# Cross-attention value product: one matmul per head in four column groups, in place of one per pair of heads in two

### Which function is being tuned?

```python
def _L0_xattn_ref(Q, K, Wq, bq, Wk, bk, Wv, bv, Wo, bo, g0, b0, g1, b1):
    H = 16
    B, Sq, D = Q.shape            # 8, 64, 256
    dh = D // H                   # 16
    Qp = Q @ Wq + bq
    Kp = K @ Wk + bk              # K is the context, 8 x 1601 x 256
    Vp = Kp @ Wv + bv
    Qh = Qp.reshape(B, Sq, H, dh).transpose(0, 2, 1, 3)
    Kh = Kp.reshape(B, -1, H, dh).transpose(0, 2, 1, 3)
    Vh = Vp.reshape(B, -1, H, dh).transpose(0, 2, 1, 3)
    scores = jnp.einsum('bhqd,bhkd->bhqk', Qh, Kh) / math.sqrt(dh)
    attn = jax.nn.softmax(scores, axis=-1)
    Oh = Qh + jnp.einsum('bhqk,bhkd->bhqd', attn, Vh)
    O = Oh.transpose(0, 2, 1, 3).reshape(B, Sq, D)
    O = _layernorm(O, g0, b0)
    O = O + jax.nn.gelu(O @ Wo + bo, approximate=False)
    O = _layernorm(O, g1, b1)
    return O
...
x = x + _L0_xattn_ref(_layernorm(x, axis=-1), ctx_1024, ...)
x = x + _L0_attn_ref(_layernorm(x, axis=-1), ...)
x = x + _L0_ffn_ref(_layernorm(x, axis=-1), ...)
```

### What does the change do?

The value product issues one matmul per head and key tile (17 weight columns, 64 moving columns), where it issued one per pair of heads (34 and 128). Four heads stand in the four groups of 32 output rows, where two pairs stood at rows 0 and 64; the products of one head's values with the other head's probabilities, which were computed and not used, are gone. The accumulators take 256 columns of the bank, so there is one copy to `osb` in place of two, two transposes in place of four, and the reciprocals and products read 16 rows apiece less spread out. The bank is set to zero once by VectorE, and the setting of `osb` to zero on GpSimd is gone.

```diff
--- before.py
+++ after.py
@@ -178,13 +178,13 @@
         qp = [setup_sb(f"qp{n}", [P, KD, T], BF16) for n in range(3)]
         setup.close()
         vaug = ab("vaug", [P, KT, H, VW])
-        osb = ab("osb", [P, H // 4 * P])
+        osb = ab("osb", [P, H // 4 * SQ])
         prob = ab("prob", [P, RP, CH * P])
         mx = ab("mx", [P, H // 2, NC])
         nm = ab("nm", [P, NPJ])
         nr = ab("nr", [P, NPJ])
         mpt = ab("mpt", [P, NPJ, 4], BF16)
-        rec = ab("rec", [P, H // 4, 2])
+        rec = ab("rec", [P, H // 8, 4])
         attn.close()
 
         o_sb = sb("o_sb", [P, NT, D])
@@ -281,6 +281,7 @@
         s_exp = sem("s_exp")
         s_pv = sem("s_pv")
         s_ocp = sem("s_ocp")
+        s_oz = sem("s_oz")
         s_otr = sem("s_otr")
         s_oev = sem("s_oev")
 
@@ -1108,8 +1109,7 @@
                     batch_queries(0)
                     pool.wait_ge(s_qt, 3)
                     pool.memset(vaug[:, :, :, DH:VW], 1.0).then_inc(s_ones, 1)
-                    pool.memset(osb[:, :], 0.0).then_inc(s_ones, 1)
-                    pool.wait_ge(s_ones, 2)
+                    pool.wait_ge(s_ones, 1)
 
             over_batches(ET.Pool, body)
             tail_pool(pool)
@@ -1193,10 +1193,7 @@
                                        ACT.Copy).then_inc(s_vev, 1)
                     if kind == "a" and n == UB - 1:
                         act.wait_ge(s_pv, i * UB)
-                        for half in range(2):
-                            r = 64 * half
-                            act.activation(osb[r:r + 2 * VW, :], bkO[r:r + 2 * VW, :], ACT.Copy
-                                           ).then_inc(s_ocp, 1)
+                        act.activation(osb[:, :], bkO[:, 0:H // 4 * SQ], ACT.Copy).then_inc(s_ocp, 1)
 
             act.wait_ge(l_wk, 32)
             act.activation(wk2[0][:, :, :], wk_sb[:, :, :], ACT.Copy).then_inc(s_wk1, 1)
@@ -1212,7 +1209,7 @@
             act.activation(wqkT[:, :, :, :].rearrange("p a k q -> p (a k q)"), bank[4][:, 0:2 * KD * QD], ACT.Copy
                            ).then_inc(s_smallc, 1)
             act.activation(b1c[:, :], bank[4][:, P:P + E_ * FT], ACT.Copy).then_inc(s_smallc, 1)
-            act.wait_ge(s_ones, 2)
+            act.wait_ge(s_ones, 1)
             body(0, True, batch_order(True), True)
             with nc.Fori(1, NB - 1, engines=(ET.Activation,)) as i:
                 body(i, False, batch_order(False), True)
@@ -1351,26 +1348,27 @@
                         g, u = divmod(n, UG)
                         if n == 0:
                             pe.wait_ge(s_vev, i * NV + NV)
-                            if not first:
-                                pe.wait_ge(s_ocp, 2 * i)
+                            if first:
+                                pe.wait_ge(s_oz, 1)
+                            else:
+                                pe.wait_ge(s_ocp, i)
                         pe.wait_ge(s_exp, b * UB + n + 1)
                         for j, t, place in unit(u):
-                            jj = g * NPJ + j
-                            r = 64 * (jj % 2)
-                            mm = pe.matmul(bkO[r:r + 2 * VW, (jj // 2) * P:(jj // 2 + 1) * P],
-                                           vaug[0:keys(t), t, 2 * jj:2 * jj + 2, :].rearrange("p h v -> p (h v)"),
-                                           prob[0:keys(t), n % RP, place * P:(place + 1) * P],
-                                           start=(t == 0 and jj < 2), stop=(t == KT - 1),
-                                           skip_group_check=True)
+                            for e in range(2):
+                                h = g * HG + 2 * j + e
+                                r = 32 * (h % 4)
+                                mm = pe.matmul(bkO[r:r + VW, (h // 4) * SQ:(h // 4 + 1) * SQ], vaug[0:keys(t), t, h, :],
+                                               prob[0:keys(t), n % RP, place * P + e * SQ:place * P + (e + 1) * SQ],
+                                               start=(t == 0 and h < 4), stop=(t == KT - 1), skip_group_check=True)
                         mm.then_inc(s_pv, 1)
                     elif kind == "o" and not first:
 
-                        pe.wait_ge(s_ocp, 2 * i)
+                        pe.wait_ge(s_ocp, i)
                         if order is not TAIL_ORDER:
                             pe.wait_ge(s_ctxT[1], i * NC + NC)
                         else:
                             pe.wait_ge(s_mrow, 2 * i)
-                        for blk in range(H // 4):
+                        for blk in range(H // 8):
                             mm = pe.transpose(bank[0][:, blk * P:(blk + 1) * P], osb[:, blk * P:(blk + 1) * P],
                                               ident[:, :])
                         mm.then_inc(s_otr, 1)
@@ -1430,6 +1428,7 @@
 
                 for n in range(2):
                     dve.memset(cxT[n][:, :, SK:SK + 1].bitcast(F32), 0.0).then_inc(s_pad, 1)
+            dve.memset(bkO[:, :], 0.0).then_inc(s_oz, 1)
             def body(i, first, order):
                 for kind, n in order:
                     if kind == "chain":
@@ -1498,18 +1497,18 @@
                     elif kind == "o" and not first:
 
                         dve.wait_ge(s_otr, i)
-                        got = [bank[0][e * SQ:(e + 1) * SQ, :].rearrange("q (k j r) -> q k j r", k=H // 4, j=2)
+                        got = [bank[0][e * SQ:(e + 1) * SQ, 0:H // 8 * P].rearrange("q (k j r) -> q k j r", k=H // 8, j=4)
                                for e in range(2)]
                         for e in range(2):
-                            dve.reciprocal(rec[e * SQ:(e + 1) * SQ, :, :], got[e][:, :, :, e * VW + DH]
+                            dve.reciprocal(rec[e * SQ:(e + 1) * SQ, :, :], got[e][:, :, :, DH]
                                            ).then_inc(s_rec, 1)
                         dve.wait_ge(s_rec, 2 * i)
-                        heads = oall[:, bass.ds(i - 1, 1), :].rearrange("q a (k j e d) -> q (a k) j e d", k=H // 4,
-                                                                        j=2, e=2)
+                        heads = oall[:, bass.ds(i - 1, 1), :].rearrange("q a (k e j d) -> q (a k) e j d", k=H // 8,
+                                                                        e=2, j=4)
                         for e in range(2):
                             mul = dve.tensor_tensor(
-                                heads[:, :, :, e, :], got[e][:, :, :, e * VW:e * VW + DH],
-                                rec[e * SQ:(e + 1) * SQ, :, :].unsqueeze(3).broadcast_to([SQ, H // 4, 2, DH]),
+                                heads[:, :, e, :, :], got[e][:, :, :, 0:DH],
+                                rec[e * SQ:(e + 1) * SQ, :, :].unsqueeze(3).broadcast_to([SQ, H // 8, 4, DH]),
                                 ALU.mult)
                         mul.then_inc(s_oev, 1)
 
@@ -1537,7 +1536,7 @@
             link(dve, dve.tensor_tensor(qtok[:, :, :], qtok[:, :, :],
                                         bkv[:, :].unsqueeze(1).broadcast_to([P, NT, D]), ALU.add))
 
-            dve.wait_ge(s_ones, 2)
+            dve.wait_ge(s_ones, 1)
             over_batches(ET.DVE, lambda i, first: body(i, first, batch_order(first)))
             body(NB, False, TAIL_ORDER)
             tail_dve(dve)
```

### What did one profiled run look like?

The page is one execution under the profiler, slowest core; times in us unless marked ns, Lnnn a source line. Parts: engine busy times, 40 slices in busy tenths (PEclk is TensorE's granted clock), DMA queues, the critical chain, the costliest instruction groups (busy, mean ns, idle before and its releaser), DMA issues.

```text
span 663.9 us, 15319 instructions
## 1 busy us (share of the span) xinstructions
PE 584.1 (88%) x5637; PEld 421.1 (63%) x5637; DVE 333.3 (50%) x736; ACT 273.3 (41%) x530; POOL 100.0 (15%) x137
## 2 busy tenths in 40 slices
PE   3967999989999999999999999999998454499997
PEld 2754767766776777677677667767766323356665
DVE  3554564655465465546646564663661655322221
ACT  2410465355545535644653564465355121022222
POOL 2221013002200300220120022013300100401111
PEclk9966899999999999999999999999999576589999
DMA  9679626834862683586278258606820910278882
GB/s 231 130 216 224 150 69 190 211 81 156 231 157 63 191 216 74 173 222 148 67 197 218 61 173 222 148 0 180 223 58 2 267 50 1 67 229 293 289 293 81
DMA packets 67447, 103.79 MB, mean 156 GB/s; under 512 B 7616, under 2 KB 46257, under 8 KB 67424
## 3 DMA queue, kind: packets, MB, share of 16 engines
q1 hardware_dynamic: 53312, 88.79, 50.0%
q10 hardware_dynamic: 13296, 13.12, 6.8%
q0 software_dynamic: 816, 1.58, 0.7%
HBM read 77.86 MB, written 25.59 MB: 156 GB/s over the span
## 4 chain that ended last, share of the span: by engine, by line
PE 69%; DVE 10%; DMA 7%; issue 5%; ACT 3%; SPq 2%; POOL 2%; DVEq 0%; POOLq 0%; ACTq 0%
PE bank L1360 14%; PE bank L1290 10%; PE bank L1315 9%; PE bank L1276 9%; PE bank L1344 9%; PE bank L722 5%; PE bank L741 4%; PE bank L1258 2%; DMA kst<-k_parts 2%; DVE cxT_part L1454 2%; DVE mx L1476 2%; DMA x_sb<-in_x 1%; DVE res L1463 1%; POOL kp L1103 1%; DMA w_sb<-in_L_ffn_W 1%
## 5 line engine op out<-in xcount | busy, mean ns | idle before, releaser
L1476 DVE TENSOR_REDUCE mx<-bank 128x1 f32<-128x512 f32 x192 | 126.6, 688 | 74.0 <-PE bank L1315 73.8
L1182 ACT ACTIVATE prob<-bank 128x512 f32<-128x512 f32 (+1 forms) x208 | 123.3, 595 | 64.2 <-PE bank L1344 64.1
L1360 PE MATMUL bank<-prob,vaug 128*34 128x128 f32 (+1 forms) x1664 | 123.2, 275 | 0.0
L1290 PE MATMUL bank<-wkv_part,cxT_part 128*128 128x256 f32 (+1 forms) x624 | 98.4, 301 | 2.0 <-DVE qtok L1532 2.0
L1276 PE MATMUL bank<-cxT_part,wk_part 128*128 128x512 f32 (+1 forms) x384 | 94.4, 384 | 2.9 <-DVE res L1463 2.9
L1290 PEld LDWEIGHTS bank<-wkv_part,cxT_part 128*128 128x128 f32 (+1 forms) x624 | 81.7, 192 | 20.2 <-issue 17.3
L1360 PEld LDWEIGHTS bank<-prob,vaug 128*34 128x34 f32 (+1 forms) x1664 | 84.8, 111 | 11.7 <-issue 0.7
L1344 PEld LDWEIGHTS bank<-qst,kst 99*128 99x128 bf16 (+1 forms) x1664 | 61.0, 99 | 46.6 <-issue 28.8
L1463 DVE SCALAR_TENSOR_TENSOR res<-bank,bkc,kp 128x512 f32<-128x512 f32 x64 | 40.5, 633 | 91.4 <-ACT kp L1167 91.3
L1103 POOL TENSOR_TENSOR kp<-res,kp 128x512 bf16<-128x512 f32 x64 | 59.3, 927 | 178.2 <-DVE kp L1470 177.0
L1344 PE MATMUL bank<-qst,kst 99*128 (+2 forms) x1664 | 85.2, 195 | 1.1 <-ACT qst L1172 0.7
(11 more groups left out here) (180 smaller groups left out, 445.5 us busy)
## 6 DMA issues: line engine op xcount, KB each, us to landing
kst<-k_parts SPq DMA_DIRECT2D x192, 200.1 KB, 5.2
w_sb<-in_L_ffn_W SPq DMA_DIRECT2D x18, 1024.0 KB, 5.8
cx<-in_ctx ACTq DMA_DIRECT2D x24, 512.0 KB, 4.2
k_parts<-kp SPq DMA_DIRECT2D x48, 256.0 KB, 4.3
k_parts<-kp SPq DMA_DIRECT2D x48, 144.2 KB, 3.7
qst<-q_parts SPq DMA_DIRECT2D x6, 256.0 KB, 4.9
a_slots<-empty SPq DMA_DIRECT2D x1, 1419.0 KB, 12.0
x_slots<-empty SPq DMA_DIRECT2D x1, 1408.0 KB, 6.1
```

The costliest lines, as they stand in the source:

```text
L1182: act.activation(prob[0:rows_, n % RP, :], bkS[n % 2][0:rows_, :], ACT.Exp).then_inc(s_exp, 1)
L1290: mm = pe.matmul(bkV[v % 2][0:keys(n), (n % 2) * D:(n % 2 + 1) * D], cxT[xp][:, k, n * P:n * P + keys(n)], wkv2[wp][:, k, :], start=(k == ...
L1360: mm = pe.matmul(bkO[r:r + 2 * VW, (jj // 2) * P:(jj // 2 + 1) * P], vaug[0:keys(t), t, 2 * jj:2 * jj + 2, :].rearrange("p h v -> p (h v)" ...
L1476: dve.tensor_reduce(mx[:, g * NPJ + j, c:c + 1], bkX[n % 2][:, :], AX.X, ALU.max).then_inc(s_mx, 1)
```

### How fast was the old version?

| what | value |
|---|---|
| time, median of 3 runs | 665.43 us (663.8 to 667.16) |
| time of the profiled execution | 666.04 us |
| its span | 663.9 us |
| PE (matmul) busy | 584.1 us, 88% of the span, 5637 instructions |
| PEld (weight load) busy | 421.1 us, 63% |
| DVE busy | 333.3 us, 50% |
| ACT busy | 273.3 us, 41% |
| chain that ended last, by engine | PE 69%, DVE 10%, DMA 7%, issue 5%, ACT 3% |
| chain, by line | L1360 14%, L1290 10%, L1315, L1276 and L1344 9% each |

### Faster or slower?

Change in run time: +14.4%.

The changed kernel takes 762.05 us (753.59 to 763.45) where the kernel before took 666.29 us in the same session: 1.1436 times as long (95% interval 1.1392 to 1.148), 96 us slower.

The account below looks back on a forecast made before the run. The prediction took TensorE to bound the kernel where the change acts; 27 us from the value product, less 10 for new gaps, plus 2 at batch ends, made 19 us saved, so about 646 us, between 630 and 676.

Parts of the forecast that it names:

- a gain of 27 us in the value product: Value product on TensorE: four column groups take 0.30 us a unit in place of 0.43, saving 0.13 for 208 units.
- 10 us back for new gaps: TensorE from "b" to "a" units: the array's shape now changes there, adding about 0.1 us for each of 104 units.
- 2 us from smaller batch ends: Batch ends: fewer transposes and copies were claimed to give perhaps 2 us.
- The rival that it named: Value product: four groups overlap no better than two, new gaps stay, about 677 us; chance of slower 0.28.
- The value product's own account: Value product and its surroundings on TensorE: 27 us gained, 10 back for gaps, 2 at batch ends, 19 in sum.
- the first one: Opening step: the kernel is bound by TensorE where the change acts, one "s", "b", "a" period taking 1.11 us.
- back to back on PE: One period of "s", "b" and "a", 313.64 to 314.75 us, was read as running on TensorE without idle time.

### Why was the prediction wrong?

The prediction was 646 us, from a gain of 27 us in the value product, 10 us back for new gaps and 2 us from smaller batch ends. The time was 762 us. The rival that it named, that four column groups overlap no better than two, at 677 us, was not what happened either. The main cause of the 96 us is the keys of the second head group: they now land after TensorE needs them, and taking their traffic away is worth 76 us. The loop body of TensorE, which no longer stays on the engine, is worth about 50 us. The value product itself gives 26 us back.

In what follows an "s" unit computes scores for the exponential, a "b" unit scores for the row maximum, an "a" unit is the value product of one bank of probabilities, and a period is one of each.

**The value product's own account was about right.** With TensorE's batch loop written out and the keys stored and loaded for the first batch only, the changed kernel took 636.1 us and the kernel before, treated the same way, 661.9: 25.8 us faster, where 19 were forecast. The "a" unit holds TensorE for 0.35 us instead of 0.53 at full clock, a gain of 0.18 us where 0.13 was forecast; between the key projections a pair of "s" and "a" units takes 0.69 us instead of 0.90. The new gap between the 64-column "b" units and the 32-column "a" units was foreseen at 0.1 us, and it is 0.1: 0.34 us from the one to the other, where it was 0.24. The Trainium skill, in "TensorEngine Tiling (Array Packing)", section "Key Properties", says that a change of the tiling mode drains the engine; this trace agrees, with those two numbers.

**The step that failed is the first one: that TensorE is the bound, and that time saved in its units is time saved at the end.** The sum had no term for waits, for the clock behind them or for the code of the loop, and gave no reason for leaving them out; they came to about 120 us (96 us slower, with 26 us given back by the value product). Two things stood next to it with nearly no room, and the change used up both.

1. *The loop body no longer stays on the engine.* This costs about 50 us. The change adds 208 matmul instructions a batch and as many weight loads, so one turn of TensorE's loop grows from 1,382 to 1,794 instructions, counted in the records of one turn. The instruction queue carried 71 packets of 16 KB instead of 14, and at each of the six branches back TensorE stood still for about 5 us ahead of the first transposes, with "issue" as the only releaser. With the loop written out, and nothing else changed, those gaps are gone and the time is 713.3 us, not 762.1 (710.8 without the slowest of its four runs); with the keys' traffic taken away the same step is worth 50 us (686.4 to 636.1). It is the length and not the kind of instruction: the kernel before, with two batches to a turn, shows gaps of 3.1 and 3.5 us at its two branches back and takes 687.8 us, against 669.0 with the batches written out. Of those 18.9 us, 6.6 are longer waits for keys (15.3 against 8.7 us), which leaves 6 us a branch; in the change it is 8 us a branch. The gaps are 5 of these, and the rest is units at half clock behind each: TensorE is busy for 573.6 us with the loop and 551.0 with it written out, both without the keys' traffic. The Trainium skill, in "Runtime: NRT & Kernel Launch", section "Instruction fetch mechanics", says that TensorE holds 2,048 instructions, refilled in blocks of 256, and that a taken branch to a target outside the current window of 2 pages waits for the fetch of the target's page. The trace agrees with the stall; as to the size, a body of 1,794 was already fetched again here, and one of 1,382, over five blocks long, was not.

2. *The second head group's keys were just in time, and TensorE now comes sooner.* Together with the clock behind the waits (3) this costs 76 us, the largest single part. About 7 of them the kernel before pays for the keys' traffic as well (669.0 to 661.9 us, written out). The keys of a batch go to memory and come back stacked, through one queue, and that chain does not get shorter when TensorE's units do. The queue's timeline in the kernel before, a batch's stores and loads for both head groups:

```profile
276.74 4.33 SPq L1039 DMA_DIRECT2D k_parts<-kp  x6
...
282.67 7.59 SPq L1048 DMA_DIRECT2D kst<-k_parts  x12
...
290.44 5.50 SPq L1039 DMA_DIRECT2D k_parts<-kp  x6
...
299.34 7.59 SPq L1048 DMA_DIRECT2D kst<-k_parts  x12
```

   The first six of the last twelve loads are issued by about 303 us and land about 5.2 us later, at 308; TensorE wants them at 308.76. The slack was under 1 us. In the kernel before, 32.6 us passed on TensorE from the last key projection of the first group to that moment (276.18 to 308.76); with the change and no keys to wait for it is 30.1 us (349.37 to 379.42 with the keys loaded for the first batch only). So the quicker units buy 2.5 us there, and the keys give none of it. In the changed kernel the chain also grew. Its queue:

```profile
393.78 4.60 SPq L1040 DMA_DIRECT2D k_parts<-kp  x6
400.50 9.04 SPq L1049 DMA_DIRECT2D kst<-k_parts  x12
409.72 3.39 SPq L1040 DMA_DIRECT2D k_parts<-kp  x6
417.72 8.72 SPq L1049 DMA_DIRECT2D kst<-k_parts  x12
```

   From the first store to the first load for the second group it took 23.9 us (393.78 to 417.72), not 22.6 (276.74 to 299.34), and the loads were issued more slowly. TensorE was ready at 423.70, 29.9 us after the first store, where it had been 32.0; of the wait of 3.87 us, about half is TensorE coming sooner and about half the keys landing later. The longer chain alone is not enough: with the old value product and TensorE's batches written out, where code streams in as well, it is 23.8 to 24.8 us in the last six batches, but there TensorE waits only 8.7 us for keys in all and the kernel takes 669.0 us. The changed kernel waits for the keys of each batch, 36.2 us in all.

3. *The wait takes the clock with it, and the lighter units don't win it back.* This is most of the 76 us: with the keys' traffic taken away TensorE's busy time falls from 624.8 to 573.6 us. In the change with TensorE's batches written out, 2 us behind a wait of 2.22 us the same "s" unit goes from 0.41 to 0.61 us, and the periods are 1.67 us, not 1.02, for the rest of the stretch, 0.65 us more for each of some ten periods. That is about 7 us a batch, three times the wait, and it happened in all six batches that waited there. In the kernel before, with its keys made to land later, the clock fell at a wait of 5.49 us as well, but with the "a" units of 34 by 128 it was back at 2.4 GHz 12 us after the wait, and within 7 to 14 us of its fall in all eight batches, though these waits were the longer ones. With no wait the new units hold 2.4 GHz throughout these stretches. So it takes the two together: a gap at which the clock drops, and units behind it at which it stays low. Why it stays low with them these runs don't show. Over the whole kernel TensorE ran 313 us at 1.2 GHz; before, 85 us. How much of that each stretch alone would get back was not separated further.

In steps from run to run: 661.9 us for the kernel before without the keys' traffic and without the loop, less 25.8 for the new value product, plus 50.3 for the branches back, plus 75.6 for the late keys and the clock behind them, is 762.0. Each step is the difference of two runs, so the sum has to close; what checks it is that in the other order the two costs come out nearly the same, 77 us for the keys and 49 for the branches.

Both places could have been looked at ahead, though not the sizes. The page before had the instruction queue at 14 packets for a program that runs 15,319 recorded instructions, which suggests that the body was held on the engine, and the change doubled one of its two commonest instructions. And a wait of 1.75 to 2.7 us for keys stood in the first batches of the trace before, a sign that this chain was next in line. The prediction read "back to back on PE" in one period and took it for the whole batch.

### What carries over to other kernels?

A row that shows an engine busy tells who is the bound now, not how far off the next one is: before a gain is counted, follow the chain that feeds the stretch behind it (here keys to memory and back) and measure its slack, since a gain larger than the slack becomes a wait. Count the instructions of a looped body whenever a change splits instructions, and look at the instruction queue's packets, because a body that stops fitting pays at every turn. And price a new gap on TensorE by the clock behind it: 2 us of waiting cost about 7 us more at 1.2 GHz, and light units may stay there.

### What did the runs show of the hardware that was not expected?

- Sixteen float32 matmul instructions of 64 columns on four column groups, each with its own weight load of 17 columns, started within about 0.2 us (0.42 us in all, 219 ns each, so (0.42 - 0.22) / 15 = 13 ns apart on average). Eight of twice the length on two groups were 48 ns apart on average (0.61 us in all, 275 ns each).
- At 1.2 GHz a unit of sixteen half-length instructions took 0.63 us and one of eight took 1.06 us, both with TensorE busy all the time; the clock returned to 2.4 GHz in stretches with the second and stayed low in stretches with the first.
- While code streams in, the keys' loads are issued a little more slowly: the first head group's twelve loads took 7.6 us in most batches of the kernel before and 8.2 to 8.8 us in most batches with TensorE's loop written out, which as a whole cost 4 to 5 us. The second group's took 7.6 us in most batches of both.
